# Fused adaLN transformer block on one core: set-up order of three engines and the place of the last routing transpose

## The chip, the cores and the metric

The kernel runs on one core of one Trainium2 chip. The metric is the device time of one execution in microseconds (us); the median of several executions counts. Every instruction is written by hand with its semaphores, so each of the engines (PE = TensorE, DVE = VectorE, ACT = ScalarE, POOL = GpSimd, SP = the queue that issues DMAs) runs its own list strictly in the order in which the code writes it.

## The reference

A transformer block with adaptive layer norm: 8 batches of 256 tokens, 128 features, 16 heads of 8, then a mixture of 8 experts (top 2) plus one shared expert.

```python
mod = (_silu(L0_c) @ L0_wmod).reshape(L0_c.shape[0], 6, 1, -1)
sa, ca, ga, sb, cb, gb = (mod[:, 0], mod[:, 1], mod[:, 2], mod[:, 3], mod[:, 4], mod[:, 5])
ga = (2 * (ga >= 0) - 1) * jnp.maximum(jnp.abs(ga), 0.25)
gb = (2 * (gb >= 0) - 1) * jnp.maximum(jnp.abs(gb), 0.25)
h = _layernorm(x, axis=-1) * (1 + ca) + sa
x = x + ga * _L0_attn_ref(h, L0_attn_w_q, L0_attn_w_k, L0_attn_w_v, L0_attn_w_o)
h = _layernorm(x, axis=-1) * (1 + cb) + sb
x = x + gb * _L0_ffn_ref(h, ...)
```

The feed-forward part computes router scores, picks two experts per token with their weights `cw`, runs all nine experts densely (`h1*h3`, swiglu, `w2`) and weights each expert's result with `cw`.

## The kernel before

**Stages.** The attention part is a software pipeline over the 8 batches. `body(b)` runs for b = -2 to 7, each in 16 slots. In `body(b)` the scores of batch b+1 are computed query-major and their row maxima are taken (PE `scores_q`, DVE `maximum`, tile `M`); the scores of batch b are computed key-major with the maxima folded in (PE `scores_k`), exponentiated (ACT `exps`) and multiplied with the values (`attend`); and the projections of batch b+2 are made. `body(-2)` and `body(-1)` are the set-up: they have no exponentials yet. The feed-forward part follows: 4 chunks of 512 tokens, in each 9 experts, each expert in two half steps (`g` and `l`), numbered 0 to 71 in all. `beside(half_step)` puts small pieces of work behind a given half step.

**Projections.** Each query or key group is a `product` of three matmuls on operands split into a high and a low half: high x high, low weight x high input, high weight x low input. The inputs are `hh` (high half) and `hl` = `hf` - `hh`. ACT writes `hf` and `hh` in `normed`, DVE writes `hl` in `h_lo`, PE multiplies in `qk_step(b, par, n, k)`, n = 0 to 3 being Q, K, Q, K. ACT then copies the high half of the result out of the PSUM bank (`hi_part`, tile `hiS`), and DVE subtracts it from the bank (`stacked`, tiles `Qst` and `stage`). From `stage` the tile `Kx` is made by `masked`.

**The first layer norm.** DVE takes statistics of the 16 token tiles. Tiles 0 to 3 (batches 0 and 1) are finished at once. For tiles 4 to 15, `variances` in slot `VAR1_AT` of `body(-1)` makes 12 aggregates and adds epsilon, ACT takes the square root in slot `STD_AT`, and DVE the reciprocal and the shift in slot `RSTD_AT`. `normalise(b)` on ACT writes `xn`. ACT's exponential table is called for in slot `EXP_TABLE_AT` by one exponential of a single column.

**The routing weights of the last chunk.** In chunk 2, DVE makes them in pieces; `expert_weights(1)` writes `cw` beside half step 48. PE transposes it (`cwT_chunk(3)`, half step `CWT_BY[3]`), ACT copies it out (`cwT_out(3)`, `CWT_OUT_BY[3]`), SP writes it to DRAM (`weights_out(3)`) and reads it back, broadcast over the partitions, as `cwB` for each expert of chunk 3. POOL multiplies with it in `expert`:

```python
                    pool.wait_ge(cwB_in[r], DMA * (len(range(r or R, NX, R)) * c + len(range(r or R, n + 1, R))))
```

**The expert loop.** For each expert, PE makes both layers' matmuls into three pairs of banks in turn: `first_layer` waits until DVE has emptied the pair used three half steps earlier (`pg_ready`, `pl_ready`). ACT adds the bias of one factor (lines 751, 759), DVE multiplies the two factors (lines 1090, 1098) and clamps them (lines 1093, 1101), POOL multiplies with `cwB` (line 543), DVE joins (line 1138, `weighted`), POOL multiplies with the sigmoid (line 552, `gate`), and PE runs `second_layer` three experts later (line 1449). On POOL `gate` of expert n-1 stands ahead of `expert` n; on DVE line 1093 of expert n stands ahead of line 1138 of expert n-1.

Of the kernel before, what the change touches and what calls it, by code (L numbers as in the profile page):

```python
# [25 lines left out]
def block_kernel(nc, x_d, w4_d, cT_d, wmod_d, w13_d, w2_d, b13_d, b2_d, sb2_d, gw_d, gb_d, ident_d, cols_d, rev_d, y_d):  # L26
    fp32, f32r = mybir.dt.float32, mybir.dt.float32r
    ALU, ACT, AX = mybir.AluOpType, mybir.ActivationFunctionType, mybir.AxisListType
# [5 lines left out]
    S = TB * P  # L34
# [26 lines left out]
    CT_AT, CT_OUT_AT = 13, 13  # L61
    QK1_AT, HI1_AT, STACK1_AT = (7, 9, 11, 13), (7, 10, 11, 13), (8, 10, 12, 14)
    XNT1_AT, H1_AT, HL1_AT = 0, 2, 5
    VAR1_AT, STD_AT, RSTD_AT = 10, 12, 14
    MODR_AT, MODR_OUT_AT, MOD1_AT, GUARD_AT = 4, 5, 6, 6
    EXP_TABLE_AT = 13
    MHI0_AT, MHI1_AT = 9, 0

    VARA_AT = 3
# [1 line left out]
    GATE_AT, LOG_AT, GEXP_AT = (3, 3, 4, 4, 6, 6, 7, 7, 11, 11, 12, 12), 11, 12  # L71
    SCORE_AT, TOP_AT, WEIGHT_AT = 12, (12, 15), 15

    CWT_BY, CWT_OUT_BY = (1, 1, 17, 50), (1, 1, 17, 50)
    OT_BY, DIV_BY, CT_BY, CT_OUT_BY = 3, 3, 10, 10
    OUT_BY, RES_BY, ST2_BY, VARC_BY, NEWTON_BY, XN2_BY = 13, 14, (10, 16), 18, (11, 12, 13), 30
    X2T_BY, H2_BY, H2L_BY, GATE_BY, LOG_BY, GEXP_BY = 33, (35, 36), 38, 39, 40, 41
# [9 lines left out]
    with ctx:  # L87
# [3 lines left out]
        def sem(name):  # L91
            return ctx.enter_context(nc.semaphore(name))
# [11 lines left out]
        mod = sb("mod", [P, 6, NB])  # L104
        mod1 = sb("mod1", [P, 6, NB])
# [17 lines left out]
        hf = [sb(f"hf{n}", [P, S]) for n in range(2)]  # L123
        hh = [sb(f"hh{n}", [P, S], f32r) for n in range(2)]
        hl = [sb(f"hl{n}", [P, S], f32r) for n in range(2)]
# [97 lines left out]
        h_ready = sem("h_ready")  # L223
        hl_ready = sem("hl_ready")
# [89 lines left out]
        def has(b, stage_of):  # L314

            return not isinstance(b, int) or 0 <= b + stage_of < NB

        def at(b, value):

            return isinstance(b, int) and b == value  # L320

        def early(b):

            return isinstance(b, int) and b == -1

        def a_bank(b, n):

            if isinstance(b, int) and b < 2:
                return bank[((A_BANK, PV_BANK, O_BANK, T_BANK), (A_BANK, PV_BANK, A_BANK, PV_BANK))[b][n]]
            return bank[A_BANK]  # L330
# [240 lines left out]
        def _(act):  # L571
# [28 lines left out]
            def normed(b, par):  # L600

                act.wait_ge(xnT_done, b + 1)
                if later(b):
                    act.wait_ge(hl_ready, b)
                if at(b, 0):
                    act.wait_ge(mod_done, 2)
                src = half_bank
                act.activation(hf[par][:], src, ACT.Identity, bias=mod[:, 0, bass.ds(b, 1)],
                             scale=mod1[:, 1, bass.ds(b, 1)]).then_inc(h_ready, 1)
                act.activation(hh[par][:], src, ACT.Identity, bias=mod[:, 0, bass.ds(b, 1)],  # L610
                             scale=mod1[:, 1, bass.ds(b, 1)]).then_inc(h_ready, 1)

            def hi_part(b, n):

# [76 lines left out]
            def body(b, par):  # L691
                last = isinstance(b, int) and b == NB - 1
                for i in range(SLOTS):
                    if i == 0 and has(b, 2) and not early(b):
                        normalise(b + 2)
                    if i == 11 and isinstance(b, int) and b == -2:
                        normalise(1)
                    if has(b, 0):
                        exps(b, i)
                    if i == MHI1_AT and has(b, 0):  # L700
                        maxima_hi(b, 1)
                    if i == (MHI00_AT if early(b) else MHI0_AT) and has(b, 1):
                        maxima_hi(b + 1, 0)
                    if last and i == GEXP_AT:
                        gate_exp(0)
                    if i == FOURTH_OUT_AT and has(b, -1):
                        attended(b - 1, 1 - par, G - 1)
                    if i == (H1_AT if early(b) else H_AT) and has(b, 2):
                        normed(b + 2, par)
                    if i in (HI1_AT if early(b) else HI_AT) and has(b, 2):  # L710
                        hi_part(b + 2, (HI1_AT if early(b) else HI_AT).index(i))
                    if at(b, -2) and i == HI_AT[2]:
                        masked(0, 0)
                    if at(b, -2) and i == SLOTS - 1:
                        masked(0, 1)
                        masked(0, 2)
                        masked(0, 3)
                    if at(b, 0) and i == MODR_OUT_AT:
                        act.wait_ge(mod_mm, 2)
                        act.activation(mod[:, 2:6, :], bank[T_BANK][:, 0:4 * NB].rearrange("p (a b) -> p a b", a=4),  # L720
                                       ACT.Identity).then_inc(mod_rest, 1)
                    if early(b) and i == EXP_TABLE_AT:
                        act.activation(sigc[:, 0:1], zcol[:], ACT.Exp)
                    if i == CT_OUT_AT and has(b, -1):
                        concat_out(b - 1)
                    if i in ATTEND_OUT_AT and has(b, 0):
                        attended(b, par, ATTEND_OUT_AT.index(i))
                    if i == V_OUT_AT and has(b, 1):
                        if isinstance(b, int) and b == -1:
                            act.wait_ge(idle_zero, 4)  # L730
                        values(b + 1, 1 - par)
                    if i == STD_AT and early(b):
                        act.wait_ge(std_in, 2)
                        act.activation(std1[:, FIRST:NT], std1[:, FIRST:NT], ACT.Sqrt).then_inc(std_done, 1)
# [432 lines left out]

        @block.tensor
        def _(pe):
            def product(out, hi, lo, rhi, rlo):  # L1170

                pe.matmul(out, hi, rhi, start=True, stop=False)  # L1172
                pe.matmul(out, lo, rhi, start=False, stop=False)  # L1173
                return pe.matmul(out, hi, rlo, start=False, stop=True)  # L1174

            pe.wait_ge(silu_done, 1)
            pe.wait_ge(wm_in[0], DMA)
            for k in range(2):
                last = pe.matmul(bank[0][:, k * NB:(k + 1) * NB], wmod[:, k, :], siluT[:], start=True, stop=True)
# [20 lines left out]

            def qk_step(b, par, n, k):

                pe.wait_ge(hl_ready, b + 1)
                if k == 0 and not (isinstance(b, int) and b < 2):
                    pe.wait_ge(stage_ready, 4 * b + n)
                if k == 0 and at(b, 1) and n >= 2:
                    pe.wait_ge(stage_ready, 4 + n - 1)
                qk, half = n % 2, n // 2
                g = 2 * half + k
                wh = wrep[0][:, qk, J * g:J * g + J].rearrange("p h c d -> p (h c d)")  # L1210
                wl = wrep[1][:, qk, J * g:J * g + J].rearrange("p h c d -> p (h c d)")
                last = product(a_bank(b, n)[:, k * S:(k + 1) * S], wh, wl, hh[par][:], hl[par][:])
                if k == 1:
                    last.then_inc(qk_mm, 1)

# [286 lines left out]
            for k in range(CT):  # L1502
                if k % TB == 0:
                    pe.wait_ge(z_ready, NC + k // TB)
                last = pe.transpose(bank[LAST_Z_BANK[k // TB]][:, k * P:(k + 1) * P], zb[:, k * P:(k + 1) * P], ident[:])
# [49 lines left out]
```

## Time and profile before

| | |
|---|---|
| median of 3 executions | 337.9 us (337.85 to 338.98) |
| the profiled execution's own time | 337.2 us |
| its span, first to last instruction | 335.4 us |
| PE / DVE / ACT / POOL busy | 304.9 / 281.7 / 215.1 / 206.3 us |
| mean granted TensorE clock | 0.987 |

The span leaves out 1.8 us at the two ends of the execution. Times in the trace count from the start of the span. The granted clock is a share of full speed: 1.00 stands for 2.4 GHz, 0.50 for 1.2 GHz.

### The profile page before, as it was taken

How to read it: one execution, taken by the hardware profiler on the slowest of the kernel's cores; microseconds unless marked ns; L12 is line 12 of the kernel's file. 1: busy time of each engine (PE TensorE's matmuls, PEld its weight loads, DVE VectorE, ACT ScalarE, POOL GpSimd, SP SyncE). 2: the span in 40 equal slices, each digit the busy share in tenths (PEclk: the TensorE clock that was granted, in tenths of full speed). 3: DMA queues.
4: the chain of work that ended last, by engine and by line, in shares of the span. 5: the costliest groups of instructions: out<-in, count | busy, mean ns of one | idle time of the engine just before them, and what ended most of it. 6: DMA issues, size and time to landing. Idle time of an engine off the chain costs nothing.

```text
span 335.4 us, 6309 instructions
## 1 busy us (share of the span) xinstructions
PE 304.9 (91%) x1884; PEld 222.0 (66%) x1884; DVE 281.7 (84%) x563; ACT 215.1 (64%) x403; POOL 206.3 (62%) x295
## 2 busy tenths in 40 slices
PE   1777898989999899999999999999999997999983
PEld 1645776767777677766676867766767674766751
DVE  6789787888888788888836799999689999999994
ACT  4535878787878889785765744555467664555451
POOL 2174657473755857378683366658977555766681
PEclk9969999999999999999999999999999999999999
DMA  6820000100000000000000222121122111231210
GB/s 184 292 92 3 5 2 5 64 4 5 4 2 5 2 2 2 0 4 4 2 4 0 88 74 65 37 90 56 50 85 66 60 64 47 75 71 63 71 56 31
DMA packets 9579, 15.39 MB, mean 46 GB/s; under 512 B 3112, under 2 KB 3888, under 8 KB 9424
## 3 DMA queue, kind: packets, MB, share of 16 engines
q1 hardware_dynamic: 9408, 14.80, 14.1%
q8 instruction: 13, 0.21, 0.3%
q10 hardware_dynamic: 144, 0.26, 0.3%
q14 instruction: 14, 0.11, 0.2%
HBM read 13.67 MB, written 1.12 MB: 44 GB/s over the span
## 4 chain that ended last, share of the span: by engine, by line
PE 55%; DVE 22%; issue 9%; POOL 7%; ACT 4%; DMA 1%; DVEq 0%; ACTq 0%; POOLq 0%
PE bank L1266 8%; PE bank L1172 8%; PE bank L1238 8%; PE bank L1174 7%; PE bank L1173 7%; PE bank L1250 5%; DVE M L886 5%; PE bank L1449 4%; DVE F L1138 3%; DVE F L1090 3%; DVE F L1098 3%; POOL F L543 2%; DVE F L1093 2%; POOL F L552 2%; PE bank L1298 2%
## 5 line engine op out<-in xcount | busy, mean ns | idle before, releaser
L886 DVE TENSOR_REDUCE M<-bank 128x2 f32<-128x512 f32 x128 | 85.7, 683 | 19.9 <-PE bank L1238 19.1
L635 ACT ACTIVATE F<-bank 128x512 f32<-128x512 f32 x128 | 73.5, 598 | 10.5 <-PE bank L1250 8.8
L552 POOL TENSOR_TENSOR F<-F 128x512 f32<-128x512 f32 x35 | 45.8, 1308 | 52.3 <-DVE F L1138 41.1
L1238 PE MATMUL bank<-Kx,Qst 128*128 128x512 f32 x128 | 59.4, 468 | 7.0 <-DVE M L886 6.7
L751 ACT ACTIVATE F<-bank,b 128x512 f32<-128x512 f32 x36 | 24.8, 689 | 52.9 <-PE bank L1174 52.9
L1250 PE MATMUL bank<-Qst,Kx 128*128 128x256 f32 x256 | 51.8, 285 | 0.0
L1250 PEld LDWEIGHTS bank<-Qst,Kx 128*128 128x128 f32 x256 | 46.9, 189 | 5.7 <-ACT F L635 0.6
L543 POOL TENSOR_TENSOR F<-F,cwB 128x512 f32<-128x512 f32 x32 | 47.2, 1475 | 0.4 <-DVE F L1093 0.4
L462 POOL TENSOR_SCALAR Kx<-stage,cols 128x256 fp32r<-128x256 f32 x96 | 45.0, 486 | 0.0
L459 POOL TENSOR_TENSOR Qst<-stage,zcol 128x256 fp32r<-128x256 f32 x24 | 14.7, 611 | 43.8 <-DVE stage L869 43.8
L1449 PE MATMUL bank<-F,w 128*128 128x512 f32 x72 | 37.3, 601 | 2.7 <-POOL F L552 2.5
L1266 PE MATMUL bank<-F,Vb 128*32 128x256 f32 x512 | 34.3, 385 | 2.9 <-ACT F L635 2.9
L1238 PEld LDWEIGHTS bank<-Kx,Qst 128*128 128x128 f32 x128 | 25.0, 195 | 16.9 <-DVE M L886 11.4
L1172 PE MATMUL bank<-Kx,w13h 128*128 128x512 f32 x72 | 34.4, 477 | 0.9 <-DVE F L1098 0.9
L618 ACT ACTIVATE hiS<-bank,cols 128x512 fp32r<-128x512 f32 x32 | 23.4, 732 | 17.8 <-PE bank L1174 15.8
L1172 PE MATMUL bank<-stage,w13h 128*128 128x512 f32 x72 | 33.6, 466 | 0.2 <-DVE F L1098 0.2
L1101 DVE TENSOR_SCALAR F<-F 128x512 f32<-128x512 f32 x36 | 31.4, 873 | 1.2
L759 ACT ACTIVATE F<-bank,b 128x512 f32<-128x512 f32 x36 | 24.7, 686 | 6.8 <-PE bank L1174 6.6
L1090 DVE SCALAR_TENSOR_TENSOR F<-bank,b,F 128x512 f32<-128x512 f32 x36 | 26.6, 740 | 2.6 <-ACT F L751 2.5
L1138 DVE SCALAR_TENSOR_TENSOR F<-F 128x512 f32<-128x512 f32 x36 | 25.5, 708 | 3.9 <-POOL F L543 3.8
L1174 PE MATMUL bank<-Kx,w13h 128*128 128x512 f32 x72 | 28.4, 394 | 0.0
L1174 PE MATMUL bank<-stage,w13h 128*128 128x512 f32 x72 | 28.3, 393 | 0.0
(147 smaller groups left out, 621.6 us busy)
## 6 DMA issues: line engine op xcount, KB each, us to landing
cwB<-cw_scratch SPq DMA_DIRECT2D x32, 256.0 KB, 3.2
F<-in_w SPq DMA_DIRECT2D x1, 2304.0 KB, 10.0
Qst<-mhl SPq DMA_DIRECT2D x64, 4.0 KB
xs<-in_x SPq DMA_DIRECT2D x3, 256.0 KB, 4.3
out_y<-ga_b SPq DMA_DIRECT2D x3, 256.0 KB, 3.5
w<-in_w SPq DMA_DIRECT2D x1, 576.0 KB, 10.9
ga_b<-ga_scratch SPq DMA_DIRECT2D x1, 512.0 KB, 4.0
xs<-in_x ACTq DMA_DIRECT2D x1, 256.0 KB, 4.2
```

The source lines that it names most:

```text
L462: last = pool.tensor_scalar(Kx[:, par, J * g + j, :], stage[:, 1, g, :].bitcast(fp32), cols[:, 3 + j:4 + j], 0.0, ALU.mult, ALU.add)
L543: pool.tensor_tensor(X[r], pg[r], cwB[:, r, :], ALU.mult).then_inc(x_ready, 1)
L552: pool.tensor_tensor(av[r], X[r], sg[r], ALU.mult).then_inc(a_ready, 1)
L635: act.activation(pt[i % PE_RING], bank[ST_BANK + i % 2][:], ACT.Exp, scale=SCALE)\
L886: dve.tensor_reduce(out=M[:, par, i % 2, 2 * (i // 2):2 * (i // 2) + 2], in_=bank[S_BANK + i % 2][:].rearrange("p (a k) -> p a k", a=2), a ...
L1090: dve.scalar_tensor_tensor(out=pg[r], in0=bank[2 * ((2 * n) % R) + 1][:], scalar=b13[:, n, 2:3], in1=t1g[r], op0=ALU.add, op1=ALU.mult).th ...
L1172: pe.matmul(out, hi, rhi, start=True, stop=False)
L1174: return pe.matmul(out, hi, rlo, start=False, stop=True)
L1238: pe.matmul(bank[S_BANK + i % 2][:], Qst[par][:, g, qt * P:(qt + 1) * P], Kx[:, par, 2 * pair:2 * pair + 2, :].rearrange("p a b -> p (a b) ...
L1250: last = pe.matmul(bank[ST_BANK + h % 2][:, k * S:(k + 1) * S], Kx[:, par, h, k * P:(k + 1) * P], Qst[par][:, h // J, :], start=True, stop ...
L1266: last = pe.matmul(bank[PV_BANK][32 * j:32 * j + 32, (g % 2) * S:(g % 2 + 1) * S], V[par][:, k, h, :], pt[h % PE_RING][:, k * S:(k + 1) * ...
L1449: last = pe.matmul(bank[Y_BANK][:], w2[:, n, :], av[n % R], start=False, stop=n == NX - 1)
```

## The change

Five edits. In `normed` of batch 0 ACT writes the high half `hh` ahead of `hf`, and the first product of the kernel waits for `h_ready` alone; its third matmul, which reads `hl`, waits for `hl_ready`. In `body(-1)` the variances go from slot 10 to slot 7, the square root from 12 to 8, reciprocal and shift from 14 to 10. The exponential table's slot goes from 13 to 12, which is ahead of the last `hi_part`. `normalise(2)` goes from slot 0 of `body(0)` to slot 13 of `body(-1)`. And `cwT_chunk(3)` and `cwT_out(3)` go from half step 50 to half step 52.

```diff
-    VAR1_AT, STD_AT, RSTD_AT = 10, 12, 14
+    VAR1_AT, STD_AT, RSTD_AT, XN_TWO_AT = 7, 8, 10, 13
-    EXP_TABLE_AT = 13
+    EXP_TABLE_AT = 12
-    CWT_BY, CWT_OUT_BY = (1, 1, 17, 50), (1, 1, 17, 50)
+    CWT_BY, CWT_OUT_BY = (1, 1, 17, 52), (1, 1, 17, 52)
...
-                act.activation(hf[par][:], src, ACT.Identity, bias=mod[:, 0, bass.ds(b, 1)],
-                             scale=mod1[:, 1, bass.ds(b, 1)]).then_inc(h_ready, 1)
-                act.activation(hh[par][:], src, ACT.Identity, bias=mod[:, 0, bass.ds(b, 1)],
-                             scale=mod1[:, 1, bass.ds(b, 1)]).then_inc(h_ready, 1)
+                for out in (hh, hf) if at(b, 0) else (hf, hh):
+                    act.activation(out[par][:], src, ACT.Identity, bias=mod[:, 0, bass.ds(b, 1)],
+                                 scale=mod1[:, 1, bass.ds(b, 1)]).then_inc(h_ready, 1)
...
-                    if i == 0 and has(b, 2) and not early(b):
+                    if i == 0 and has(b, 2) and not early(b) and not at(b, 0):
                         normalise(b + 2)
...
+                    if early(b) and i == XN_TWO_AT:
+                        normalise(2)
                     if early(b) and i == EXP_TABLE_AT:
                         act.activation(sigc[:, 0:1], zcol[:], ACT.Exp)
...
-            def product(out, hi, lo, rhi, rlo):
+            def product(out, hi, lo, rhi, rlo, low_half=None):
 
                 pe.matmul(out, hi, rhi, start=True, stop=False)
                 pe.matmul(out, lo, rhi, start=False, stop=False)
+                if low_half is not None:
+                    pe.wait_ge(hl_ready, low_half)
                 return pe.matmul(out, hi, rlo, start=False, stop=True)
...
-                pe.wait_ge(hl_ready, b + 1)
+                first = at(b, 0) and n == 0 and k == 0
+                if first:
+                    pe.wait_ge(h_ready, 1)
+                else:
+                    pe.wait_ge(hl_ready, b + 1)
```

The line numbers of the changed kernel are one higher on DVE and one lower on part of ACT. On DVE in `body(-1)`, from the maxima of slot 10 on, the kernel before has (`M` maxima, `mv` and `std` variances, `rstd` and `shift` the reciprocal and shift, `Qst` and `stage` the four `stacked` of batch 1):

```order
L886 TENSOR_REDUCE M<-bank 128x2
L869 TENSOR_TENSOR stage<-bank,hiS 128x512
L818 BN_AGGR mv<-st 128x2 x12
L821 TENSOR_SCALAR std<-mv 128x12
L886 TENSOR_REDUCE M<-bank 128x2 x2
L869 TENSOR_TENSOR Qst<-bank,hiS 128x512
L886 TENSOR_REDUCE M<-bank 128x2 x2
L1033 RECIPROCAL rstd<-std 128x12
L836 SCALAR_TENSOR_TENSOR shift<-mv,rstd 128x12
L869 TENSOR_TENSOR stage<-bank,hiS 128x512
```

and the changed kernel, from the two maxima right behind batch 1's `hl` (slots 6 and 7) on:

```order
L887 TENSOR_REDUCE M<-bank 128x2 x2
L819 BN_AGGR mv<-st 128x2 x12
L822 TENSOR_SCALAR std<-mv 128x12
L887 TENSOR_REDUCE M<-bank 128x2
L870 TENSOR_TENSOR Qst<-bank,hiS 128x512
L887 TENSOR_REDUCE M<-bank 128x2
L893 TENSOR_TENSOR mhl<-bank,mhl 8x256
L887 TENSOR_REDUCE M<-bank 128x2
L1034 RECIPROCAL rstd<-std 128x12
L837 SCALAR_TENSOR_TENSOR shift<-mv,rstd 128x12
L870 TENSOR_TENSOR stage<-bank,hiS 128x512
```

The variances now stand ahead of the maxima of slot 8 (they stood behind the second `stacked`), and reciprocal and shift ahead of the second `stacked` (they stood ahead of the fourth).

On ACT, over the same part of the program, the kernel before has:

```order
L618 ACTIVATE hiS<-bank,cols 128x512 x2
L626 ACTIVATE Vb<-bank 128x32x8
L734 ACTIVATE std<-std 128x12
L618 ACTIVATE hiS<-bank,cols 128x512
L723 ACT_TABLE_LOAD
L723 ACTIVATE sigc<-zcol 128x1
L590 ACTIVATE xn<-xs,shift,rstd 128x128 x2
L635 ACTIVATE F<-bank 128x512
```

and the changed kernel:

```order
L735 ACTIVATE std<-std 128x12
L598 ACTIVATE mhl<-bank 8x256
L617 ACTIVATE hiS<-bank,cols 128x512 x2
L625 ACTIVATE Vb<-bank 128x32x8
L724 ACT_TABLE_LOAD
L724 ACTIVATE sigc<-zcol 128x1
L617 ACTIVATE hiS<-bank,cols 128x512
L590 ACTIVATE xn<-xs,shift,rstd 128x128 x2
```

The square root went ahead of `mhl` (the high half of the first maxima), and the table load with its exponential ahead of the fourth `hiS`.

On PE in chunk 2, from the last three matmuls of expert 7's first half step on, the kernel before has (`w13h`, `w13l` the weights' halves, `cw` the routing weights):

```order
L1172 MATMUL bank<-Kx,w13h 128x512
L1173 MATMUL bank<-Kx,w13l 128x512
L1174 MATMUL bank<-Kx,w13h 128x512
L1359 MATMUL bank<-ident,cw 8x128 [waits yo_ready,cw_done]
L1359 MATMUL bank<-ident,cw 8x128 x3
L1172 MATMUL bank<-Kx,w13h 128x512 [waits pg_ready]
```

and the changed kernel, from the layer-two matmul behind expert 7's second half step on:

```order
L1457 MATMUL bank<-F,w 128x512 [waits a_ready]
L1173 MATMUL bank<-Kx,w13h 128x512 [waits pl_ready]
L1174 MATMUL bank<-Kx,w13l 128x512
L1177 MATMUL bank<-Kx,w13h 128x512
L1173 MATMUL bank<-Kx,w13h 128x512
L1174 MATMUL bank<-Kx,w13l 128x512
L1177 MATMUL bank<-Kx,w13h 128x512
L1367 MATMUL bank<-ident,cw 8x128 [waits yo_ready,cw_done]
L1367 MATMUL bank<-ident,cw 8x128 x3
L1173 MATMUL bank<-Kx,w13h 128x512 [waits pg_ready]
```

The four transposes moved behind 12 matmuls of layer one and one of layer two.

## Rows read from the trace of the kernel before

**Rows 1.** The page: busy us, share of the span and instructions, by engine.

```profile
PE 304.9 (91%) x1884; PEld 222.0 (66%) x1884; DVE 281.7 (84%) x563; ACT 215.1 (64%) x403; POOL 206.3 (62%) x295
```

**Rows 2.** Chain that ended last: start us, us, what; first product.

```profile
9.48 0.46 ACT hh L610
...
9.97 0.44 DVE hl L857
...
10.54 0.55 PE bank L1172
11.10 0.21 PE bank L1173
```

**Rows 3.** Stretches: us, busy by engine, PEclk, DMA share, GB/s.

```profile
16.50:19.87 3.37, 1.75 (x7) 0.82 (x6) 2.78 (x5) 2.89 (x7) 2.40 (x6) 0.98 0.67 279
19.87:26.70 6.83, 6.67 (x21) 4.65 (x22) 5.60 (x10) 1.06 (x2) 4.40 (x6) 0.51 0.00 0
...
27.00:38.00 11.00, 7.92 (x50) 6.27 (x49) 9.90 (x30) 8.24 (x17) 8.04 (x18) 1.00 0.02 5
```

**Rows 4.** DVE in order of time: start, busy us, [idle before, releaser]; body(-1).

```profile
24.77 0.69 DVE L886 TENSOR_REDUCE M<-bank 128x2 f32<-128x512 f32 x1 [0.97 <-PE bank L1238]
...
28.28 0.90 DVE L818 BATCH_NORM_AGGREGATE mv<-st 128x2 f32<-128x6 f32 x12
...
29.34 1.27 DVE L886 TENSOR_REDUCE M<-bank 128x2 f32<-128x512 f32 x2
...
32.33 0.21 DVE L1033 RECIPROCAL rstd<-std 128x12 f32<-128x12 f32 x1
...
32.75 0.69 DVE L869 TENSOR_TENSOR stage<-bank,hiS 128x512 fp32r<-128x512 f32 x1
```

**Rows 5.** ACT in order of time, body(-1).

```profile
29.04 0.37 ACT L626 ACTIVATE Vb<-bank 128x256 f32<-128x256 f32 x1
...
31.32 0.78 ACT L618 ACTIVATE hiS<-bank,cols 128x512 fp32r<-128x512 f32 x1 [1.64 <-PE bank L1174]
32.11 1.28 ACT L723 ACT_TABLE_LOAD   x1
33.41 0.20 ACT L723 ACTIVATE sigc<-zcol 128x1 f32<-128x1 f32 x1
```

**Rows 6.** All engines in order of time, around the last routing transposes.

```profile
282.69 0.73 DVE L1090 SCALAR_TENSOR_TENSOR F<-bank,b,F 128x512 f32<-128x512 f32 x1
...
284.02 0.19 DVE L1022 TENSOR_TENSOR cw<-xn,lg 128x32 f32<-128x32 f32 x1
...
284.27 0.60 PE L1359 MATMUL bank<-ident,cw 128*8 128x128 f32 x4 [1.36 <-DVE cw L1022]
...
284.62 0.48 PE L1172 MATMUL bank<-Kx,w13h 128*128 128x512 f32 x1
```

**Rows 7.** DVE in order of time, chunk 3.

```profile
301.60 0.73 DVE L1093 TENSOR_SCALAR F<-F 128x512 f32<-128x512 f32 x1
...
308.65 0.75 DVE L1090 SCALAR_TENSOR_TENSOR F<-bank,b,F 128x512 f32<-128x512 f32 x1 [0.41 <-ACT F L751]
309.44 0.43 DVE L1093 TENSOR_SCALAR F<-F 128x512 f32<-128x512 f32 x1
...
312.71 0.75 DVE L1090 SCALAR_TENSOR_TENSOR F<-bank,b,F 128x512 f32<-128x512 f32 x1 [0.60 <-ACT F L751]
```

**Rows 8.** POOL in order of time, chunk 3.

```profile
300.58 1.46 POOL L543 TENSOR_TENSOR F<-F,cwB 128x512 f32<-128x512 f32 x1
...
307.92 1.47 POOL L543 TENSOR_TENSOR F<-F,cwB 128x512 f32<-128x512 f32 x1
...
311.80 1.48 POOL L543 TENSOR_TENSOR F<-F,cwB 128x512 f32<-128x512 f32 x1
```

**Rows 9.** The page's DMA issues: count, KB each, us to landing.

```profile
cwB<-cw_scratch SPq DMA_DIRECT2D x32, 256.0 KB, 3.2
```

More of the change, by code:

```diff
@@ L1211, in qk_step @@
                 wl = wrep[1][:, qk, J * g:J * g + J].rearrange("p h c d -> p (h c d)")
-                last = product(a_bank(b, n)[:, k * S:(k + 1) * S], wh, wl, hh[par][:], hl[par][:])
+                last = product(a_bank(b, n)[:, k * S:(k + 1) * S], wh, wl, hh[par][:], hl[par][:],
+                               1 if first else None)
                 if k == 1:
```

## The prediction

> **What bounds the kernel now.** The page comes first: PE is busy 91% of the span, DVE 84% [rows 1]. Neither decides alone; which wait ends last has to be read at each place that the change touches. So I read the chain of work that ended last at the start of the kernel, then the engines in order of time over the set-up and over chunks 2 and 3, and the granted clock by stretches.
>
> At the start there is one chain. ACT writes `hf`, then `hh`, DVE makes `hl` from both, and only then does the first product begin; PE stands idle meanwhile [rows 2]. Its matmuls follow each other at 0.21 us, 256 columns each, which is the pace of 1.2 GHz. Everything behind hangs on these products.
>
> Between 19.87 and 26.70 us the granted clock is 0.51, so nearly all of it at 1.2 GHz, and PE is busy 6.67 of 6.83 us [rows 3]. Before it fell, from 16.50 to 19.87, PE had been busy only 1.75 of 3.37 us [rows 3], in short pieces between DVE's maxima. In this stretch DVE waits for PE once for 0.97 us, just ahead of the maxima of slot 8 [rows 4]. From there on to 33 us DVE works almost without a gap, and PE and ACT wait for it: here DVE is the bound.
>
> In chunk 2, PE ends the first half step of expert 7 and then stands still for 1.36 us until DVE has written the routing weights [rows 6]. In chunk 3, DVE in turn waits twice for PE by way of ACT, 0.41 and 0.60 us [rows 7]. A PE delay at 284 us that comes out as DVE idle time at 308 and 312 us is how the two places belong together.
>
> **The change, part by part.**
>
> High half first. The first of the two activations ends at 9.48; PE begins 0.14 us behind what it waits for (from 9.97 + 0.44 = 10.41 to 10.54) [rows 2]. So the first product begins at 9.62, its two matmuls on `hh` take 0.55 and 0.21 us, to 10.38, and the third waits for `hl`, which comes at 10.41 as before, since both activations are needed for it. It then starts at 10.54, where the first started. Two matmuls of 0.21 us have left the chain: 0.42 us. The extra wait costs nothing, because PE would wait there anyhow.
>
> Variances from slot 10 to slot 7. They occupy DVE from 28.28 to 29.34, 1.06 us [rows 4]. Their new place is right ahead of the maxima of slot 8, where DVE idles 0.97 us for PE. So 0.09 us shows there and 1.06 us leaves the dense part: 0.97 us gained. If that cover were gone, nothing would be gained (the third rival).
>
> Reciprocal and shift from slot 14 to 10. From 32.33 to 32.75, 0.42 us [rows 4], in both orders in the dense part. In the new place they stand ahead of the second `stage` and use up the 0.42 us that the first product gained; behind the old place those 0.42 us come back. Net 0. The square root waits on ACT for the variances ahead of `mhl`; ACT has 1.06 us of work in the 6.83 us there [rows 3], so I cost it at nothing.
>
> The table load. It now stands ahead of the fourth `hiS`, on which the fourth `stage` hangs. `Vb` ends at 29.04 + 0.37 = 29.41 [rows 5], so with the lead of 0.42 at 28.99. Load and exponential take 33.41 - 32.11 = 1.30 us to the exponential's start and 0.1 more: 30.4. The fourth `hiS` takes 0.78: it ends at 31.2. The fourth `stage` would start at 32.75 - 1.39 = 31.36. So the load is hidden with about 0.15 us to spare. This load is the one part that speaks against the change, for its cover is thin. `normalise(2)` behind it, two activations, moves out of the way of the first exponentials; those are released by PE and DVE, which are not ready sooner than computed, so it gains nothing.
>
> The Trainium skill (ScalarE: Activation LUTs, section What ACT_TABLE_LOAD costs) counts a drain of the engine to the load and gives some 2.66 us for every switch. The trace has 1.30 us from the load's start to the next activation, with an activation right ahead of it, so it does not bear the drain out. By the page the fourth `hiS` would end some 1.2 us after it is needed, and the set-up would gain an estimated 0.2 us; by the row it gains 1.39.
>
> Set-up together: 0.42 + 0.97 = 1.39 us earlier at the fourth `stage`. The work behind it is released by DVE and PE alone, with no transfer at a fixed time in it, so the lead goes through the loop unchanged.
>
> The last transposes. Without the wait, PE's next half step is released by DVE's line 1090, which ends at 282.69 + 0.73 = 283.42; PE follows a DVE release by 0.06 us (284.02 + 0.19 to 284.27), so at 283.48 and not 284.62: 1.14 us. The transposes cost 284.62 - 284.27 = 0.35 us [rows 6] and are paid one expert later, without a wait, since `cw` is long written. Net on PE 0.79 us. Now what of it arrives. DVE's line 1090 of expert 4 in chunk 3 started at 308.65 after 0.41 us of idling [rows 7]; it starts at 308.24. But line 1093 behind it starts at 309.03, while POOL's line 543 runs until 307.92 + 1.47 = 309.39 [rows 8]. Beside POOL this instruction is slow: 0.73 us against 0.43 alone, and it ended at 302.33, 0.29 us behind POOL's end at 302.04 [rows 7, 8]. So it ends at 309.68, against 309.87 before, and the lead is 0.19. For expert 5, DVE is free at 312.71 - 0.60 - 0.19 = 311.92, and PE's lead allows 312.71 - 0.79 = 311.92. Its line 1093 begins 0.79 us later as before, POOL ends at 311.80 + 1.48 - 0.19 = 313.09, so it ends at 313.38 against 313.50 + 0.43 = 313.93. The lead is 0.55 us, and from there the end is DVE's. Bounds: 0 if DVE's loop with POOL takes it all, 0.79 if line 1093 stays fast.
>
> The weights' way to POOL becomes later by at most one expert, 4.06 us (308.65 to 312.71): transposes at 288.3, copy out by 290.3 (my bound, behind two activations of 0.8 us at most), 3.2 us for the read to land [rows 7, 9]: 293.5. The first use is at 300.58 [rows 8]. So 7.1 us are left for the write to DRAM, which moves 16 KB where the read moves 256 KB in 3.2 us. It is hidden.
>
> **The sum.** 1.39 + 0.55 = 1.94 us. The profiled execution took 337.2, so 335.3; it lies 0.7 us below the median of 337.9, so I predict **336.0 us**.
>
> **The rivals.**
>
> First, the tail gives nothing, because the loop of DVE and POOL takes its lead: 337.9 - 1.39 = 336.5. For it: DVE is dense from 284 to 308. Against it: the two waits of rows 7 are there.
>
> Second, the clock is better: the set-up's first products reach 2.4 GHz sooner because PE starts earlier. Half of the 22 matmuls left would each save 0.1 us, 1.1 at most; ACT and DVE between them let perhaps 0.6 through: 335.4, at best 334.9.
>
> Third, the cover of the variances is gone, as when PE has the full clock at slot 8 and DVE no longer waits 0.97 us: 336.0 + 0.97 = 336.9 or 337.0.
>
> Fourth, the load blocks ACT longer in its new place. Were it twice its 1.30 us, the fourth `hiS` would end at 32.5, 1.14 us behind the 31.36 at which it is needed: 337.1. (The page on ScalarE points this way.)
>
> Fifth, the set-up does not move at all, since something unseen ends last there: 337.9 - 0.55 = 337.3.
>
> Sixth, slower: the low clock lasts on over the set-up's second half, because PE's work is spread otherwise. From 27 to 38 PE is busy 7.92 us at full clock with 3.08 us idle [rows 3]. At half the clock it adds at most 7.92, of which the idle time takes 3.08: 4.84. That gives 336.0 + 4.8 = 340.8. It decides once it adds over 3.6 us, which is 1.9 to cancel the gain and 1.7 for half a per cent. Against it: PE has more to do per microsecond after 27 us in the new order, not less.
>
> **How the numbers follow.** The likeliest case has 0.48, with its own range 335.5 to 336.5. The rivals have, in order, 0.17, 0.09, 0.14, 0.04, 0.03 and 0.05. The range 335.1 to 337.3 leaves out the sixth, half of the fifth and the best part of the second, some 0.1, and keeps the rest of the two tenths for what I have not seen. Half a per cent, about what a measurement of this kernel can tell from no change, is 1.7 us: under 336.2 counts as faster. That takes 0.34 of the likeliest case, all of the second and 0.05 of the first: 0.48. Slower has 0.04, no difference 0.48.
>
> **What would show it.** In the profile of the changed kernel: the first product's two matmuls start near 9.6 and the third near 10.5; DVE's 12 aggregates stand near 23.4 with at most 0.1 us of idle behind them; the fourth `stage` of `body(-1)` starts near 31.4; the fourth `hiS` ends ahead of it; PE has no wait over 0.1 us before line 1367; DVE's idle time ahead of line 1091 in chunk 3 is gone, and line 1094 is slow where it was fast. The prediction is wrong if the low clock begins or ends elsewhere by more than a microsecond, if the fourth `hiS` ends late, or if chunk 3 begins with the same lead as the end of the set-up and ends with no more.

## The result, and the profile after

The changed kernel takes 335.59 us (median of 7 executions, 334.84 to 337.09), the kernel before 337.9 in the same set (7, 337.29 to 340.36). The ratio is 0.9914 with an interval of 0.9886 to 0.9942: faster by 0.9%, all of the interval beyond the half per cent. The forecast was 336.0 and its range 335.1 to 337.3. The time lies in the range, 0.4 us under the forecast. The gain is 2.31 us where 1.94 was forecast, and "faster" had been given no more chance than "no difference".

The profiled execution took 335.0 us with a span of 333.2 (before 337.2 and 335.4). On the page, busy time hardly moved against [rows 1]:

```profile
PE 304.9 (92%) x1884; PEld 221.4 (66%) x1884; DVE 282.3 (85%) x563; ACT 215.1 (65%) x403; POOL 206.0 (62%) x295
```

The work is the same, so the 2.2 us are waits. Where they went is read from a **lead**: the start of one DVE instruction in the profile before, less the start of the same instruction in the other profile. At DVE's maxima (numbered in order of time) and its fused `clamp` steps it is:

| place (time before, us) | lead of the changed kernel, us |
|---|---|
| maxima 0 (17.46) | 0.93 |
| maxima 8 (24.77) | 0.88 |
| maxima 12 (29.94) | 1.70 |
| maxima 16 to 32 (33.96 to 51.93) | 2.13 |
| maxima 36 (57.13) | 1.54 |
| maxima 124 (160.63), chunks 0 to 2 | 1.52 to 1.55 |
| chunk 3, 306.52 | 1.59 |
| chunk 3, 310.38 | 1.78 |
| chunk 3, 314.45, and to the end | 2.16 |

So there are three places: a gain in the set-up, a loss between 52 and 57 us, a gain in chunk 3. A lead also holds whatever differs between two executions of one and the same kernel; how much that is shows in the experiments.

**The start.** ACT, DVE and PE in order of time (start, busy, [idle before, releaser]); they answer to [rows 2]:

```profile
8.64 0.56 ACT L609 ACTIVATE hh<-bank,mod 128x256 fp32r<-128x256 f32 x1 [0.84 <-PE bank L1201]
9.10 0.56 ACT L609 ACTIVATE hf<-bank,mod 128x256 f32<-128x256 f32 x1
```

```profile
9.34 0.55 PE L1173 MATMUL bank<-hh,wrep 128*128 128x256 f32 x1 [0.75 <-ACT hh L609]
...
10.17 0.58 PE L1177 MATMUL bank<-hl,wrep 128*128 128x256 f32 x1
10.54 0.42 PE L1173 MATMUL bank<-hh,wrep 128*128 128x256 f32 x1
```

ACT's first activation starts 0.28 us earlier than before (8.92): `x` arrived sooner in this execution (the first statistics, which wait for its transfer, start at 4.68 us and not at 4.96), which is no part of the change. PE begins on `hh` alone. The fourth matmul starts at 10.54 where it started at 11.32, 0.78 earlier, and 0.50 without the arrival; forecast was 0.42.

**The set-up.** DVE in order of time, against [rows 4]:

```profile
22.80 0.89 DVE L819 BATCH_NORM_AGGREGATE mv<-st 128x2 f32<-128x6 f32 x12
23.73 0.17 DVE L822 TENSOR_SCALAR std<-mv 128x12 f32<-128x12 f32 x1
23.89 0.69 DVE L887 TENSOR_REDUCE M<-bank 128x2 f32<-128x512 f32 x1
...
26.62 0.20 DVE L1034 RECIPROCAL rstd<-std 128x12 f32<-128x12 f32 x1
26.86 0.17 DVE L837 SCALAR_TENSOR_TENSOR shift<-mv,rstd 128x12 f32<-128x12 f32 x1
...
30.64 0.68 DVE L870 TENSOR_TENSOR stage<-bank,hiS 128x512 fp32r<-128x512 f32 x1
```

The 0.97 us wait ahead of the maxima of slot 8 is gone. The variances fill it, and the lead falls across them by 0.05 (0.93 to 0.88). The fourth `stage` starts at 30.64 and not at 32.75. ACT, against [rows 5]:

```profile
27.65 0.38 ACT L625 ACTIVATE Vb<-bank 128x256 f32<-128x256 f32 x1
28.04 1.28 ACT L724 ACT_TABLE_LOAD   x1
29.34 0.20 ACT L724 ACTIVATE sigc<-zcol 128x1 f32<-128x1 f32 x1
29.64 0.78 ACT L617 ACTIVATE hiS<-bank,cols 128x512 fp32r<-128x512 f32 x1
```

The fourth `hiS` ends at 30.42, 0.22 us ahead of the `stage` that needs it (0.15 was forecast). From the load's start to the next activation 1.30 us pass, as before, so the drain that the Trainium skill adds (ScalarE: Activation LUTs, What ACT_TABLE_LOAD costs) shows in neither place.

**The loss.** Between 52 and 57 us batch 3's `hl`. First the changed kernel, then the kernel before (DVE, POOL and PE in order of time):

```profile
54.66 0.99 DVE L858 TENSOR_TENSOR hl<-hf,hh 128x256 fp32r<-128x256 f32 x1 [0.85 <-issue]
...
54.77 0.62 POOL L443 TENSOR_SCALAR w13h<-F 128x512 fp32r<-128x512 f32 x1
...
55.71 0.39 PE L1173 MATMUL bank<-hh,wrep 128*128 128x256 f32 x1 [0.30 <-DVE hl L858]
```

```profile
56.78 0.42 DVE L857 TENSOR_TENSOR hl<-hf,hh 128x256 fp32r<-128x256 f32 x1 [0.84 <-issue]
...
56.89 0.79 POOL L443 TENSOR_SCALAR w13h<-F 128x512 fp32r<-128x512 f32 x1
```

Each time the two instructions start 0.11 us apart, `hl` first. Before, `hl` took 0.42 and POOL's rounding 0.79; now the rounding takes 0.62 and `hl` 0.99, ending 0.26 us behind POOL's end (55.39). One of the two is held until the other is done. What differs is which. The Trainium skill (SBUF — State Buffer, SBUF: two separate sides) calls the port pair that VectorE and GpSimd share an exclusive lock, held for a whole instruction; a VectorE instruction with two inputs in SBUF, as `hl` has, needs it against a GpSimd instruction that reads SBUF. The trace agrees in that one of the two waits for the other to end. The same section of the Trainium skill gives the pair to the one that starts first; the starts in these profiles do not tell which that is, for `hl` starts 0.11 us ahead both where it is free and where it is held. The held `hl` costs 0.59 us of the lead, and nothing gives it back.

**The tail.** Against [rows 6]; DVE and PE in order of time, chunk 2:

```profile
281.15 0.73 DVE L1091 SCALAR_TENSOR_TENSOR F<-bank,b,F 128x512 f32<-128x512 f32 x1
...
281.94 0.51 PE L1173 MATMUL bank<-Kx,w13h 128*128 128x512 f32 x1 [0.57 <-DVE F L1091]
...
285.68 0.60 PE L1367 MATMUL bank<-ident,cw 128*8 128x128 f32 x4
```

PE restarts 0.06 us behind line 1091's end, as worked out, and the transposes start without a wait. The read of `cwB` is issued at 289.80, lands in some 3.1 us (the profile's page), and its first use is near 299 (300.58 before [rows 8], less the lead). DVE in chunk 3, against [rows 7]:

```profile
306.58 0.74 DVE L1091 SCALAR_TENSOR_TENSOR F<-bank,b,F 128x512 f32<-128x512 f32 x1
307.35 0.72 DVE L1094 TENSOR_SCALAR F<-F 128x512 f32<-128x512 f32 x1
...
310.47 0.75 DVE L1091 SCALAR_TENSOR_TENSOR F<-bank,b,F 128x512 f32<-128x512 f32 x1
311.26 0.50 DVE L1094 TENSOR_SCALAR F<-F 128x512 f32<-128x512 f32 x1
```

Both waits (0.41 and 0.60) are gone. Line 1094 is slow at 307.35, where it had been fast: it ends at 308.07, behind POOL's line 543 (306.33 + 1.46 = 307.79). The lead grows by 0.19 and then by 0.38, to 0.57 in all; forecast were 0.19 and 0.55.

### The profile page after: what moved, and what is told of

The parts are those of the page before. It is cut to its first block, busy times and chain, and to the rows that moved or that the text cites. A ratio compares the mean times of both kernels' runs of the same rounds, so it can differ in the third digit from the quotient of the medians.

```text
span 333.2 us, 6309 instructions
## 1 busy us (share of the span) xinstructions
PE 304.9 (92%) x1884; PEld 221.4 (66%) x1884; DVE 282.3 (85%) x563; ACT 215.1 (65%) x403; POOL 206.0 (62%) x295
## 4 chain that ended last, share of the span: by engine, by line
PE 53%; DVE 23%; issue 10%; POOL 7%; ACT 4%; DMA 1%; DVEq 1%; ACTq 0%; POOLq 0%
PE bank L1274 9%; PE bank L1173 7%; PE bank L1246 7%; PE bank L1177 7%; PE bank L1174 7%; DVE M L887 6%; PE bank L1258 5%; PE bank L1457 4%; DVE F L1139 3%; DVE F L1091 3%; DVE F L1099 3%; POOL F L543 2%; POOL F L552 2%; DVE F L1094 2%; PE bank L1306 2%
## 5 line engine op out<-in xcount | busy, mean ns | idle before, releaser
L1174 PE MATMUL bank<-Kx,w13l 128*128 128x512 f32 x72 | 28.2, 392 | 0.0
## 6 DMA issues: line engine op xcount, KB each, us to landing
w<-in_w SPq DMA_DIRECT2D x1, 576.0 KB, 10.2
```

## The experiments

Twelve runs, in three sets; the kernels of a set ran on one chip beside the kernel before. Times are medians, with the range and the number of executions.

| run | median (range, n), us | ratio to before (95%) |
|---|---|---|
| before, set 1 | 338.35 (337.2 to 340.89, 33) | |
| e1_high_first | 338.12 (337.21 to 339.64, 12) | 0.9990 (0.9970 to 1.0009) |
| e2_slots | 337.13 (335.76 to 338.23, 12) | 0.9958 (0.9938 to 0.9979) |
| e3_transposes | 337.77 (336.38 to 338.69, 12) | 0.9974 (0.9955 to 0.9994) |
| e5_split_waits | 336.15 (334.62 to 337.91, 10) | 0.9927 (0.9902 to 0.9951) |
| before, set 2 | 338.58 (337.55 to 340.73, 17) | |
| e7_changed_again | 335.68 (335.11 to 336.6, 6) | 0.9910 (0.9884 to 0.9935) |
| e8_split_waits_again | 335.94 (334.54 to 337.04, 6) | 0.9905 (0.9876 to 0.9934) |
| e6_table_late | 337.51 (336.07 to 339.0, 12) | 0.9967 (0.9947 to 0.9986) |
| e9_filled | 336.28 (336.13 to 336.54, 6) | 0.9926 (0.9905 to 0.9947) |
| before, set 3 | 338.38 (337.23 to 339.76, 23) | |
| e10_both_guards | 336.12 (334.69 to 337.13, 6) | 0.9926 (0.9906 to 0.9945) |
| e11_high_first_guards | 337.73 (337.06 to 337.96, 10) | 0.9974 (0.9964 to 0.9985) |
| e12_before_guards | 337.99 (337.67 to 338.6, 11) | 0.9987 (0.9974 to 1.0001) |
| e13_table_late_guards | 337.13 (335.15 to 337.6, 7) | 0.9946 (0.9927 to 0.9965) |

**The parts alone.** On the kernel before, first the activations' order with PE's split wait:

```diff
-                act.activation(hf[par][:], src, ...)   # then hh
+                for out in (hh, hf) if at(b, 0) else (hf, hh):
...
+                if first:
+                    pe.wait_ge(h_ready, 1)
```

> The kernel before with the high half first in batch 0 alone. My theory (the parts add): the third matmul starts where the first did, and the lead on DVE's maxima is 0.4 to 0.5 us from batch 0 on; the reciprocal and shift stay in their old slots, so the lead is not spent and shows at the end: 0.4 to 0.5 us less, ratio 0.9985 to 0.999. Rival (the clock): the earlier start moves the stretch at half clock against the work, and the lead at the maxima of slot 8 differs from 0.45 by more than 0.2 us in either direction.

Then the slots alone, and the transposes alone:

```diff
+    VAR1_AT, STD_AT, RSTD_AT, XN_TWO_AT = 7, 8, 10, 13
+    EXP_TABLE_AT = 12
```

> The kernel before with the slots of body(-1) alone (variances, root, reciprocal and shift, table load, normalise(2)). My theory: the variances fit into DVE's 0.97 us of waiting at slot 8, 0.1 us shows there, and 0.97 us of lead stands at the fourth stage; since the high half is not first, reciprocal and shift push the second stage 0.4 us later than before and give it back. Ratio 0.997. Rival (the two parts need each other): without the lead of the first product the fourth hiS is late behind the table load, and less than 0.7 us of lead is left at the fourth stage.

```diff
+    CWT_BY, CWT_OUT_BY = (1, 1, 17, 52), (1, 1, 17, 52)
```

> The kernel before with the last routing transposes at half step 52 alone. My theory: nothing changes before 284 us; PE's wait of 1.36 us is gone, the lead is 0 until DVE's first wait of chunk 3 and 0.55 to 0.65 us from its second on: ratio 0.998. Rival (the tail gives nothing, DVE's loop with POOL takes it): under 0.2 us at the end.

The medians gain 0.23, 1.22 and 0.58 us, 2.03 together, where the whole change gained 2.31, and 2.90 in its repeat (338.58 - 335.68). e1's interval holds 1, so its runs show no gain. In e3's profile the lead grows in chunk 3 by 0.57 (0.46 to 1.03), and its `hl` of batch 3 took 0.43. In e1 and e2 chunk 3 adds nothing, and `hl` of batch 3 took 0.99.

e3 also shows how far a lead can be trusted. It has the set-up of the kernel before, and yet leads it by 0.64 us at maxima 16. An earlier `x` makes 0.36 of that (first activation at 8.56). The other 0.28 come mostly at two places: the maxima behind `mhl` begin 0.33 us behind `mhl`'s start (0.49 in the kernel before), and at the fourth `stage` of batch 0 DVE waits less, first in the kernel before, then in e3:

```profile
16.85 0.69 DVE L869 TENSOR_TENSOR stage<-bank,hiS 128x512 fp32r<-128x512 f32 x1 [0.39 <-ACT hiS L618]
```

```profile
16.34 0.69 DVE L870 TENSOR_TENSOR stage<-bank,hiS 128x512 fp32r<-128x512 f32 x1 [0.24 <-ACT hiS L617]
```

e2 and e12, which leave the first product as it was, wait 0.24 there too. So 0.28 us of the set-up's lead belong to the one profiled execution of the kernel before, and not to an edit.

In e1's profile the start gives 0.39 at maxima 16, and then DVE waits:

```profile
38.86 0.42 DVE L858 TENSOR_TENSOR hl<-hf,hh 128x256 fp32r<-128x256 f32 x1 [1.27 <-ACT hh L609]
```

The stretches of the same kernel (us, busy by engine, PEclk) say why:

```profile
17.00:24.00 7.00, 6.22 (x16) 3.64 (x17) 5.89 (x10) 2.15 (x5) 6.43 (x10) 0.57 0.33 137
31.70:38.50 6.80, 6.41 (x24) 5.14 (x23) 4.81 (x10) 5.36 (x11) 5.31 (x11) 0.50 0.02 5
```

A second stretch at 1.2 GHz lay at 31.7 to 38.5 us, and it cost 1.45 us (0.39 to -1.06). This execution took 339.64 us, the slowest of e1's twelve, so the stretch explains this profile and not the median.

**Is the held `hl` the loss?** The changed kernel, with a wait of POOL for that `hl` ahead of the weights' rounding:

```diff
                 else:
+                    if at(b, 0):
+                        pool.wait_ge(hl_ready, 4)
                     split_w13(b + 3)
```

> The changed kernel with one wait added on POOL: the split of expert 3's weights in body(0) waits until DVE has made batch 3's hl (hl_ready at 4). In the changed kernel's trace that hl took 0.99 us beside POOL's split, against 0.42 before, and the lead fell from 2.13 to 1.53 us there. My theory (a tie for the port that the two instructions share): hl takes 0.42 us again, the lead stays at 2.1 us through the loop and the kernel is 0.5 to 0.6 us faster than the changed one, about 334.4 in fast runs at the same clock. Rival (the long hl has another cause, or POOL's later split delays the next copies): no gain or a loss against the changed kernel.

The changed kernel and this one were then both run once more, side by side:

> The changed kernel again, unaltered, beside the others and with its own profile. My theory: the three parts measured apart (0.2, 1.2 and 0.6 us by their medians) add up to 2.0 to 2.3 us, ratio about 0.9935. In its profile batch 3's hl either takes 0.42 us or is held by POOL's split to 0.99 us; in three of three profiles with a set-up edit and without a guard it was held. Rival (the first comparison's 0.9914 holds and the parts help each other): ratio 0.9915 or below.

> The changed kernel with POOL's split of expert 3's weights behind batch 3's hl, now on the same chip and beside the changed kernel itself. Port theory: hl takes 0.42 us in every execution and the kernel is about 0.5 us faster than the changed one where that one loses the tie. Rival (the tie is lost only in some executions, or something else gives it back): no difference over 0.2 us between the two medians.

With the wait, DVE and POOL at the place read (e8):

```profile
55.27 0.43 DVE L860 TENSOR_TENSOR hl<-hf,hh 128x256 fp32r<-128x256 f32 x1 [0.84 <-issue]
...
55.78 0.62 POOL L443 TENSOR_SCALAR w13h<-F 128x512 fp32r<-128x512 f32 x1 [0.37 <-issue]
```

Both are fast, and the lead passes 52 to 57 us unchanged in e5 (0.07 to 0.06) and e8 (1.51), while it falls from 2.00 to 1.43 in e7. The cause of the loss is shown. The medians don't show the 0.5 to 0.6 us that were expected back: 336.15, 335.94, and 336.12 in e10 (below), against 335.68 in e7 and 335.59 in the first comparison. They mix executions with different granted clocks: 7 of the changed kernel's 13 executions have a mean clock of 0.987 or more, and 4 of the 22 with the wait. At 0.987 or 0.988 these four took 334.54 to 334.69 and the changed kernel 334.97 to 335.59. At 0.981 to 0.984 they took 335.77 to 336.49 (14 executions, median 336.09) and the changed kernel 335.95 to 336.60 (4, median 336.36). So a gain of 0.3 to 0.5 us is supported at equal clock, and not shown.

**The table load in its old place.** The changed kernel with the load back in slot 13 and `normalise(2)` back in `body(0)`, then the same with both of POOL's waits (`hl_ready` 3 ahead of the rounding in `body(-1)`, 4 in `body(0)`), which e10 puts on the changed kernel alone:

```diff
-    EXP_TABLE_AT = 12
+    EXP_TABLE_AT = 13
```

```diff
                 else:
+                    if at(b, 0):
+                        pool.wait_ge(hl_ready, 4)
+                    if at(b, -1):
+                        pool.wait_ge(hl_ready, 3)
                     split_w13(b + 3)
```

> The changed kernel with the exponential table's slot back at 13 and normalise(2) back at slot 0 of body(0); the rest as changed. Theory of the rows: the load is hidden in both places (the fourth hiS has 0.2 us to spare ahead of the fourth stage), and the first exponentials, which come from 31.6 us on, would now be 0.7 to 1.0 us later behind load and normalise(2); of that DVE's wait for batch 2's hh (0.85 us) takes nothing off, because the fourth exponential waits for PE. So 0 to 0.3 us slower than the changed kernel. Rival (the load is paid as well as its drain, 2.7 us by the page on ScalarE, in its early place): this kernel is faster than the changed one by 1 us.

> The changed kernel with the table load and normalise(2) back in their old places, and both guards. Without guards this version's batch 2 hl started 0.23 us behind POOL's split and took 1.32 us, and a lead of 2.23 us fell to 0.98. Port theory: with the guards hl takes 0.42 us and the lead falls by 0.2 to 0.4 us only, by which ACT is later; the kernel is 0.2 to 0.4 us slower than the changed one with guards. Rival (ACT itself is the bound once the load is late): the lead still falls by 1 us or more.

> The changed kernel with both of POOL's weight splits kept behind the low halves they meet: expert 2's split in body(-1) behind batch 2's hl, expert 3's in body(0) behind batch 3's. Port theory: in the profile both hl take 0.42 us and the lead on DVE's maxima is 1.5 to 2.1 us and does not fall between 34 and 57 us; time 335.0 to 335.7 by median, 0.4 to 0.6 below the changed kernel at the same granted clock. Rival (the waits delay POOL's copies of batch 2, or the gain is lost later): within 0.2 us of the changed kernel or slower.

e6 is 1.8 us slower than e7 (337.51, 335.68), where 0 to 0.3 were expected. Its lead is 2.23 at maxima 16 and 0.98 at maxima 20. There POOL and DVE read:

```profile
35.70 1.27 POOL L445 TENSOR_TENSOR w13l<-F,w13h 128x512 fp32r<-128x512 f32 x1
...
35.93 1.32 DVE L858 TENSOR_TENSOR hl<-hf,hh 128x256 fp32r<-128x256 f32 x1 [0.97 <-ACT hh L609]
```

In e13:

```profile
37.27 0.42 DVE L862 TENSOR_TENSOR hl<-hf,hh 128x256 fp32r<-128x256 f32 x1 [0.97 <-ACT hh L613]
...
37.78 0.62 POOL L443 TENSOR_SCALAR w13h<-F 128x512 fp32r<-128x512 f32 x1 [1.39 <-DVE hl L862]
```

Without the meeting the old place costs 0.38 us (lead 0.91 to 0.53, where e10 keeps its 1.52), with it 1.25. The medians of e13 and e10 are 1.0 us apart (337.13, 336.12), and their executions at a mean clock of 0.989 and 0.988 0.46 (335.15, 334.69, one each). So by the traces this part of the change is worth 0.4 us by ACT's own order and 0.9 us because `hl` of batch 2 starts ahead of POOL's 1.3 us instruction. In the changed kernel it is ahead by 0.12 us: DVE at 35.68, POOL at 35.80.

**The waits on earlier kernels.** On e1's kernel and on the kernel before:

> The kernel before with the high half first and both guards. With the guards the port can take nothing, so this is the price of the edit alone. My theory: 0.4 to 0.5 us under the kernel before with guards, in the same chip's runs and in the lead on the maxima. Rival (the first product's lead is absorbed before the end of the set-up): no difference to the kernel before with guards.

> The kernel before with both guards and nothing else. In its profile DVE won both meetings by 0.07 and 0.11 us, so by the port theory, if that holds in every execution, the guards change nothing: within 0.2 us of the kernel before. Rival (the kernel before loses a meeting in some executions too): its median falls by 0.3 to 0.6 us and its executions scatter less.

e11's lead is 0.53 at maxima 0 and at maxima 16, and 0.52 at the last `clamp`. Its `x` came 0.11 us later than in the kernel before, and 0.15 us of the lead are the shorter wait at the fourth `stage`, which e12 has without the edit. That leaves 0.49 us for the high half. The medians of e11 and e12 differ by 0.26 (0.4 to 0.5 were expected). e11 and e12 scatter by 0.9 us in 10 and 11 executions, where the kernel before scatters by 2.5 in the 23 of the same set. e12's median is 0.39 us lower, but its interval holds 1: that the kernel before also loses such meetings in some executions is supported, not shown.

**The clock in the set-up.** The changed kernel with matmuls that nobody reads, one ahead of the first transposes and two in each of the first seven slots:

```diff
+                    if early(b) and i < 7:
+                        for k in range(FILL):
+                            pe.matmul(bank[ST_BANK + k % 2][:, 0:S], ..., hh[0][:], start=True, stop=True)
```

> The changed kernel with matmuls added whose results nobody reads: one of 256 columns ahead of the first transposes and two of 256 columns behind each of the first seven query-major scores of batch 0, written to the banks of the key-major scores, which are idle then. Clock theory (the stretch at half clock near 18 to 25 us costs 1 us or more, and PE's short work between the maxima is what comes ahead of it): the granted clock stays at full level through the set-up, the lead grows by 0.5 to 1.2 us, and the executions scatter less. Rival (DVE bounds that stretch in the new order, so the clock costs little there): the clock may stay up, but the kernel is within 0.3 us of the changed one or slower by the added matmuls.

The stretches, first of the changed kernel, then of e9:

```profile
17.60:24.50 6.90, 6.24 (x17) 3.76 (x17) 6.35 (x23) 1.84 (x5) 5.75 (x9) 0.51 0.10 41
```

```profile
17.00:25.00 8.00, 7.13 (x38) 5.30 (x38) 7.73 (x24) 3.21 (x8) 6.49 (x10) 1.00 0.11 44
...
326.00:330.00 4.00, 3.61 (x4) 1.12 (x4) 1.55 (x2) 0.00 (x0) 0.31 (x1) 0.57 0.00 0
```

At 2.4 GHz the lead at maxima 16 is 2.08, against 2.13 with the stretch at 1.2 GHz; from maxima 0 on it grows by 1.28 and 1.20. So full clock, with the added matmuls that it took, brings next to nothing. DVE is busy 6.35 of the 6.90 us, so this stretch can cost the changed set-up 0.55 us at most.

A longer one costs more. In the profiles of e5 and e13, which have the changed set-up as well, it ends only at 28.0 and 27.4 us (e5):

```profile
17.80:28.00 10.20, 9.60 (x27) 6.17 (x27) 8.72 (x26) 3.10 (x8) 6.38 (x10) 0.50 0.23 93
```

There the lead grows from maxima 0 to 16 by 0.05 and 0.19, 1.15 and 1.01 less than in the changed kernel.

e9 is 0.6 us slower than e7 in the median, though its executions lie within 0.4 us. Its lead is 2.07 at the last `clamp`, but its span is only 0.87 us shorter than that of the kernel before: the other 1.20 us went behind it, where a stretch at 1.2 GHz begins at 326.3. In e7 it begins at 328.2 and costs 0.80:

```profile
328.00:334.10 6.10, 2.47 (x6) 0.62 (x5) 0.78 (x2) 1.02 (x2) 0.00 (x0) 0.51 0.13 43
```

Ten of the 14 profiles have such a stretch at the end, at a cost of 0.69 to 1.28 us; the kernel before, the first profile of the changed kernel, e2 and e12 have none. The changed kernel is on both sides (e7 with a mean clock of 0.981, its first profile with 0.987), so this is scatter between executions and no effect of the change.

## Why the prediction came out as it did

**High half first: right.** 0.42 forecast, 0.50 in the changed kernel without the arrival, 0.49 in e11.

**The variances, and reciprocal and shift: right.** The cover of 0.97 us held and 0.05 us showed (0.09 forecast). The third rival, that the cover would be gone, is refuted. The 1.06 us came back at maxima 12 less the 0.42 us of reciprocal and shift (lead 1.04 at maxima 10, 1.70 at 12), and the 0.42 us at maxima 16 (2.13), as worked out.

**The set-up's sum: a little too small.** 1.39 was forecast. Measured is 2.13, less 0.28 for the arrival: 1.85. Another 0.28 of it e3's profile has without any edit of the set-up. The edits are left with 1.57: 0.50 at the first product (0.42 forecast) and 1.07 in the slots (0.97 forecast; from maxima 0 to 16 the lead grows by 1.20 in the changed kernel and by 0.13 in e3). e2 and e12, both with the longer stretch at 1.2 GHz, say the same: 0.22 against -0.86, so 1.08.

**The table load and `normalise(2)`: right that the load is hidden, wrong that nothing is gained.** The fourth `hiS` has 0.22 us to spare. The fourth rival, a load that blocks longer, is refuted. But the step "`normalise(2)` behind it ... gains nothing" failed: with load and `normalise(2)` in the old places, 0.38 us are lost even with POOL's waits. Load and `normalise(2)` were not tried apart, so which of the two brings it stays open.

**"The lead goes through the loop unchanged": wrong by 0.6 us.** This is the step that failed: the working says that the work behind the set-up is released by DVE and PE alone, and puts no term there. The runs show 0.59 us, one `hl` that took 0.99 us in place of 0.42 because POOL's rounding of weights held it. I looked at what releases DVE and PE, and not at who holds what they share. Batch 3's `hl` is the instruction to watch; it was held in all 6 profiles that have an edit of the set-up and no wait of POOL (the changed kernel, e1, e2, e6, e7, e9), went free in the kernel before and e3, and in all 6 with the wait (e5, e8, e10 to e13). Batch 1's `hl`, which also meets POOL's work on the weights and has no wait in any version, took 0.47 to 1.07 us (0.76 in the kernel before).

**The last transposes: right.** PE restarts where it was said, 0.19 and then 0.57 us arrive (0.19 and 0.55), `cwB` is in time. Every kernel with this part gains 0.54 to 0.57 in chunk 3, and those without it (e1, e2, e11, e12) nothing. The first rival is refuted.

**The sum.** 1.39 + 0.55 was to be 1.94. In the traces the edits gave 1.57 - 0.61 + 0.07 + 0.57 = 1.60; with 0.28 from the arrival and 0.28 that e3 has too it makes the 2.16 at the last `clamp`. So the working was 0.3 us too high for what it describes, mainly by the loop's loss, and the medians gained more than forecast (2.31 and 2.90). At a mean clock of 0.987 or more the kernel before has a median of 337.28 and the changed kernel of 335.11 (7 executions each over all sets): 2.17 apart. Some 0.6 us of that no part accounts for. That 1.94 lies near 2.17 is luck, not the worth of its terms.

**The clock.** The second rival (the first products reach 2.4 GHz sooner, up to 1.1 us more) came true in a small part only: of the first 24 matmuls of 256 columns all behind the second start 0.21 us apart in the kernel before, and in the changed kernel the last three start 0.11 to 0.14 us apart. e9 at full clock has the same lead. The 0.21 us stand beside a granted clock of 1.00 (8 to 16.5 us); in the stretch at 0.51 these matmuls are 0.21 us apart too, and behind it 0.12, so here the spacing and not the granted clock tells the level. The fifth rival, a set-up that does not move, is refuted. The sixth, a low clock in the second half, is no effect of the change, but it exists as scatter: e1's second stretch cost 1.45 us; in e2, e5, e12 and e13 the first lasted to between 27.4 and 28.0 us, and in e2 and e12 their leads were 0.6 lower at maxima 8 than at maxima 0 (0.05 in the changed kernel). Over the three sets, the kernel before took 337.2 to 337.6 us at a mean granted clock of 0.988 (one execution 338.7) and 338.9 to 340.9 at 0.976 or less. The changed kernel took 334.84 to 335.59 at 0.987 or more, and 335.95 to 337.09 at 0.979 to 0.982. I took 0.7 us between profile and median to carry over; 0.6 did (335.0 and 335.59).

**The chances.** "No difference" had 0.48 because the forecast stood 0.2 us beyond the half per cent. The four rivals with a smaller gain (the first, third, fourth and fifth, 0.38 together) were all refuted.

**Open.** What makes the 0.6 us of the gain that the parts leave over; why the same gap of 0.11 us lets DVE go first in one kernel and POOL in another; and why the lead of e3, e5, e10 and e13 shrinks slowly over the loop (e10: 1.51 at maxima 36, 1.25 in chunk 2), which it does not in the changed kernel, e1, e7, e8, e9, e11 and e12. No version here is clearly faster than the changed kernel.

## What to carry to other kernels

Costing a moved step needs two lists: what its new neighbours wait for, and which long GpSimd instruction a two-input VectorE instruction will now meet. When a whole program is shifted by a microsecond, look through it for pairs of the two engines that start within 0.2 us of each other; each is a tie that can go the other way for the rest of the run. A PE stall is worth only what DVE later stands idle for, and that is read one or more units further on. Before a lead of some tenths is put down to an edit, it should be read in a kernel that lacks the edit: here two profiles with the same set-up were 0.64 us apart.

## What the hardware showed that I had not expected

- GpSimd can win against a VectorE instruction that the profile starts 0.11 us earlier: `hl` took 0.99 us in place of 0.42, and 1.32 when POOL had begun 0.23 us ahead.
- A wait of GpSimd for `hl` settled the tie every time: 0.42 or 0.43 us in six profiles of six.
- What a stretch at 1.2 GHz costs depends on its length and on who waits: one of 6.8 us in the changed set-up, where DVE is busy nearly all the time, cost next to nothing (lead 2.13 against 2.08 at 2.4 GHz with added matmuls), one of 10.2 us there 1.0 to 1.15 us, and one of 6.8 us where PE is waited for 1.45 us.
- A stretch at 1.2 GHz near the end cost 0.69 to 1.28 us in 10 of 14 profiles and was missing in the other 4; the changed kernel had it in one profile and not in the other.
